# A depthwise-convolution gate on one core: the statistics of a group norm taken three units ahead, with their averages at other pairs

## The chip, the cores and the metric

The kernel runs on one core of one Trainium2 chip. The time is device microseconds of one execution. The core has five engines with a program each: TensorE (PE; its weight loads are PEld), VectorE (DVE), ScalarE (ACT), GpSimd (POOL) and SyncE (SP, which here only issues transfers). They meet through semaphores. Sixteen DMA engines move data between the chip's memory (HBM) and the core's memory (SBUF); TensorE writes to PSUM.

## The reference

The input x is 32 images of 112 x 112 with 96 channels. Each image is normalized in 32 groups of 3 neighbouring channels (over height, width and the 3 channels), convolved with a 5 x 5 depthwise kernel, and the result gates the normalized input, to which x is added.

```
def _gn(v, G=32, eps=1e-5):
    g = v.reshape(B_, H_, W_, G, C_ // G)
    m = jnp.mean(g, axis=(1, 2, 4), keepdims=True)
    s = jnp.var(g, axis=(1, 2, 4), keepdims=True)
    return ((g - m) / jnp.sqrt(s + eps)).reshape(v.shape)

def _L0_conv_ref(x, kernel, alpha, bias):
    conv = lax.conv_general_dilated(x, kernel[:, :, None, :], window_strides=(1, 1), padding='SAME',
                                    dimension_numbers=('NHWC', 'HWIO', 'NHWC'), feature_group_count=ch)
    gate = conv * alpha[0, 0] + bias[0, 0]
    return gate * x + x

x = x + _L0_conv_ref(_gn(x), L0_conv_kernel, L0_conv_alpha, L0_conv_bias)
```

## The kernel before

A unit is one group of 3 channels for 16 of the 32 images, so there are 64 units. A unit is cut into 12 jobs (4 strips of rows times 3 channels), which are handled two at a time: 6 pairs, p = 0 to 5. In memory a unit lies as three chunks of 896 KB, chunk c for the pairs 2c and 2c + 1. Five units have a place in SBUF (`X_SLOTS`), and the normalized unit g has two.

What each engine does, in the order of its own program:

- **SP** loads the first five units. Then, for each unit u, it goes through store(u-1, 1), load(u+4, 0), store(u-1, 2), load(u+4, 1), in every second unit the convolution's taps, store(u, 0), load(u+4, 2). A store waits until GpSimd has added the second pair of its chunk, a load waits until the store of what lay in its place has landed. One wait holds up everything behind it.
- **VectorE** takes the statistics of a unit, 16 instructions (line 228), one an image; the first of them waits for all three chunks. When TensorE has averaged them over the partitions, `subtract_mean`, `square_offsets` and `sum_squares` (lines 239 to 252, 4 instructions) make the variance's input; when TensorE has averaged that and ScalarE has taken the root, lines 257 to 276 (5 instructions) make scale and shift. Between these stand the six gates of unit u (line 284), each of which waits for its pair's convolution and reads it from PSUM.
- **TensorE** convolves pair after pair (line 378, 32 matrix multiplications for a pair). Those for the lower half of a pair stand in the call for the next pair, so `convolve(p + 1)` completes pair p. PSUM holds three pairs: `convolve(p)` waits for the gate of pair p - 3. Between them stand the averages (line 345), the means and the squares, each in two halves, one ahead of a `convolve` and one behind it.
- **ScalarE** normalizes the next unit into g (line 199, 16 instructions), takes the root (line 192) and scales the taps (line 186). Normalizing unit u+1 waits for its scale and shift and for the gates of unit u-1.
- **GpSimd** adds each gated pair to x in place (line 462), which is what is stored.

While unit u is gated, VectorE makes the coefficients of unit u+2 (`near`) and takes the first statistics of unit u+3 (`far`).

Of the kernel before, what the change touches and what calls it, by code (L numbers as in the profile page):

```python
# [25 lines left out]
UNIT_IMAGES = 16  # L26
UNITS_PER_GROUP = IMAGES // UNIT_IMAGES
UNITS = GROUPS * UNITS_PER_GROUP
# [22 lines left out]
def build(nc, x_in, taps_in, masks_in, alpha_in, bias_in, matrices_in, out):  # L51
# [5 lines left out]
    with ExitStack() as ctx:  # L57
# [161 lines left out]
        def _(dve):  # L219
            STEPS = 6  # L220

            def statistics(u, images):
                slot = u % X_SLOTS
                for b in images:
                    if b == 0:
                        for c in range(CHUNKS):
                            dve.wait_ge(x_loaded[slot][c], (u // X_SLOTS + 1) * 16)
                    last = nc.vector.bn_stats(moments[:, u % 2, b].rearrange("p e n -> p (e n)"),  # L228
                                              x[:, slot, :, b, :])
                    if b == UNIT_IMAGES - 1:  # L230
                        last.then_inc(moments_ready, 1)

            def step_done(u, n):
                dve.wait_ge(dve_step, u * STEPS + n)
# [15 lines left out]
            def sum_squares(u):  # L250
                step_done(u, 2)
                nc.vector.tensor_reduce(square_sum[:], moments[:, u % 2, :, :, 0:3:2], AXIS.XY,  # L252
                                        ALU.add).then_inc(square_sum_ready, 1)
# [20 lines left out]
            def find_shift(u):  # L274
                step_done(u, 6)
                nc.vector.scalar_tensor_tensor(shift[:, u % 2], mean_ps, -1.0, rstd[:, u % 2],  # L276
                                               ALU.mult, ALU.mult).then_inc(coefficients_ready, 1)

            def gate(u, p):
                pair = u * PAIRS + p  # L280
                dve.wait_ge(pair_convolved, pair + 1)
                if pair >= T_SLOTS:
                    dve.wait_ge(pair_added, pair - T_SLOTS + 1)  # L283
                nc.vector.scalar_tensor_tensor(  # L284
                    t[:, pair % T_SLOTS],
                    conv[pair % PSUM_PAIRS][:, :, :, 0:PATCHES].rearrange("p n b j -> p (n b) j"),
                    bias_plus_one[:, 0:1],
                    g[:, u % G_SLOTS, 2 * p:2 * p + 2, :, 1:1 + PATCHES].rearrange("p n b j -> p (n b) j"),
                    ALU.add, ALU.mult).then_inc(pair_gated, 1)
# [10 lines left out]
            for u in range(2):  # L300
# [6 lines left out]
                newton_correction(u)  # L307
                correct_rstd(u)
                find_shift(u)
            statistics(2, range(0, 9))  # L310

            for u in range(UNITS):
                near, far = u + 2, u + 3
                gate(u, 0)
                if near < UNITS:
                    statistics(near, range(9, 12))
                gate(u, 1)
                if near < UNITS:
                    statistics(near, range(12, 16))
                gate(u, 2)  # L320
                if far < UNITS:
                    statistics(far, range(0, 2))
                gate(u, 3)
                if near < UNITS:
                    subtract_mean(near)
                    square_offsets(near)
                    sum_squares(near)
                gate(u, 4)
                if far < UNITS:
                    statistics(far, range(2, 5))  # L330
                gate(u, 5)
                if far < UNITS:
                    statistics(far, range(5, 9))
                if near < UNITS:
                    invert_root(near)
                    newton_product(near)
                    newton_correction(near)
                    correct_rstd(near)
                    find_shift(near)

        @block.tensor
        def _(pe):
# [18 lines left out]
            def average_squares(u, half):  # L361
                if half == 0:
                    pe.wait_ge(square_sum_ready, u + 1)
                else:
                    pe.wait_ge(half_averaged, 2 * u + 2)
                for into in range(2):
                    last = average(into, half, 1, var_ps, square_sum, half == 0, half == 1)
                last.then_inc(var_ready if half else half_averaged, 1)
# [71 lines left out]
                    average_squares(u, half)  # L440
            for u in range(UNITS):
                for p in range(PAIRS):
                    if 2 <= u + 1 < UNITS and p == 0:
                        average_squares(u + 1, 0)
                    if u + 2 < UNITS and p == 4:
                        average_means(u + 2, 0)
                    convolve(u * PAIRS + p)
                    if 2 <= u + 1 < UNITS and p == 0:
                        average_squares(u + 1, 1)
                    if u + 2 < UNITS and p == 4:  # L450
                        average_means(u + 2, 1)
            convolve(UNITS * PAIRS)

        @block.gpsimd
# [128 lines left out]
```

## Time and profile before

| | before |
|---|---|
| time, median of 3 runs (lowest to highest) | 1093.99 us (1093.96 to 1094.96) |
| the profiled execution: its time, its span | 1094.77 us, 1093.0 us |
| TensorE busy | 950.8 us (87%) |
| VectorE busy | 940.9 us (86%) |
| GpSimd busy | 805.5 us (74%) |
| ScalarE busy | 659.1 us (60%) |
| share of the DMA engines' time in the main queue | 90.4%, 360.67 MB |
| granted TensorE clock, mean | 0.998 |

The span runs from the first instruction to the last. A busy time is the union of an engine's instructions. The DMA share is the time that packets took, over 16 engines; it is a mean over the start, where loads alone run, the middle, and an end in which stores alone are left.

### The profile page before, as it was taken

Reading aid. Unit: us, or ns where it says so; the run is one execution under the profiler, and the core shown is the slowest. Engines: PE = TensorE matmul, PEld = TensorE weight load, DVE = VectorE, ACT = ScalarE, POOL = GpSimd, SP = SyncE. Lnnn points to the kernel's source line nnn. Section 1 sums busy time; section 2 is a strip of 40 time slices with the busy share of each in tenths; the row PEclk is TensorE's granted clock in tenths of the full one; section 3 lists DMA queues with packets and bytes.
Section 4 is the critical chain, followed back from the end, with each engine's and each line's share of the span. In section 5 each row is a group of like instructions: output and inputs, shape, how many; then the busy total and the mean of one; then the engine's idle time right before and its main releaser. Section 6 shows DMA issues by size and latency. Waiting matters only on the chain.

```text
span 1093.0 us, 32329 instructions
## 1 busy us (share of the span) xinstructions
PE 950.8 (87%) x13824; PEld 660.2 (60%) x13824; DVE 940.9 (86%) x1989; ACT 659.1 (60%) x1186; POOL 805.5 (74%) x388
## 2 busy tenths in 40 slices
PE   0889889889889889889889889889889889899897
PEld 0556656566656566556566566656566566666564
DVE  5798898898898898898898898898898898898873
ACT  3565665665765665765665765665755655755661
POOL 0377777777777777777777777777777777777787
PEclk9999999999999999999999999999999999999999
DMA  9599999999999999999999999999999999999744
GB/s 356 215 348 351 339 346 340 344 345 348 344 346 339 348 344 347 342 344 343 348 344 347 344 343 337 350 353 337 350 338 339 348 353 340 344 345 336 278 170 203
DMA packets 60624, 362.73 MB, mean 332 GB/s; under 512 B 7105, under 2 KB 11329, under 8 KB 60481
## 3 DMA queue, kind: packets, MB, share of 16 engines
q1 hardware_dynamic: 60480, 360.67, 90.4%
q8 instruction: 108, 1.77, 0.6%
q14 instruction: 36, 0.29, 0.1%
HBM read 184.49 MB, written 176.16 MB: 330 GB/s over the span
## 4 chain that ended last, share of the span: by engine, by line
DVE 51%; PE 34%; issue 14%; DMA 1%; DVEq 0%; SPq 0%; POOLq 0%; POOL 0%; ACT 0%
DVE moments L228 33%; PE conv L378 31%; DVE t L284 13%; PE averages L345 3%; DVE scratch L261 1%; DVE scratch L266 1%; DVE rstd L271 1%; DVE rstd_raw L257 1%; DMA x<-x_in 1%; DVEq L283 0%; DVE shift L276 0%; POOLq L57 0%; POOL x L462 0%; SPq L123 0%; DVE square_sum L252 0%
## 5 line engine op out<-in xcount | busy, mean ns | idle before, releaser
L462 POOL TENSOR_TENSOR x<-x,t 128x896 f32<-128x896 f32 x384 | 805.3, 2097 | 283.0 <-DVE t L284 282.9
L378 PE MATMUL conv<-g,weights 64*64 64x448 f32 (+1 forms) x12288 | 938.2, 450 | 18.8 <-DVE t L284 18.8
L378 PEld LDWEIGHTS conv<-g,weights 64*64 64x64 f32 x12288 | 631.2, 133 | 277.3 <-issue 114.1
L199 ACT ACTIVATE g<-x,shift,rstd 128x336 f32<-128x336 f32 x1024 | 580.8, 661 | 161.5 <-DVE shift L276 161.5
L284 DVE SCALAR_TENSOR_TENSOR t<-conv,bias_plus_one,g 128x896 f32<-128x896 f32 x384 | 439.5, 1145 | 118.9 <-PE conv L378 118.9
L228 DVE BATCH_NORM_STATS2 moments<-x 128x6 f32<-128x336 f32 x1024 | 447.7, 496 | 4.2 <-DMA x<-x_in 4.2
L192 ACT ACTIVATE std<-averages,eps 128x16 f32<-128x16 f32 x64 | 17.6, 275 | 235.5 <-PE averages L345 235.5
L345 PE MATMUL averages<-moments,matrices 64*64 64x16 f32 x1024 | 49.6, 209 | 113.9 <-DVE moments L228 113.7
L345 PEld LDWEIGHTS averages<-moments,matrices 64*64 64x64 f32 x1024 | 45.3, 136 | 144.6 <-DVE moments L228 121.0
L186 ACT ACTIVATE weights<-taps,tap_scale 128x504 f32<-128x504 f32 x96 | 61.4, 705 | 0.0
L345 PEld LDWEIGHTS averages<-square_sum,matrices 64*64 64x64 f32 x512 | 40.4, 133 | 2.9 <-DVE square_sum L252 2.0
L345 PE MATMUL averages<-square_sum,matrices 64*64 64x16 f32 x512 | 35.2, 193 | 1.9 <-DVE square_sum L252 1.8
L257 DVE RECIPROCAL rstd_raw<-std 128x16 f32<-128x16 f32 x64 | 15.1, 236 | 2.5 <-ACT std L192 2.5
L252 DVE TENSOR_REDUCE square_sum<-moments 128x16 f32<-128x64 f32 x64 | 14.1, 220 | 2.2
L239 DVE TENSOR_TENSOR scratch<-moments,averages 128x32 f32<-128x32 f32 x64 | 12.5, 195 | 2.9 <-PE averages L345 2.9
L247 DVE SCALAR_TENSOR_TENSOR moments<-scratch,offset 128x32 f32<-128x32 f32 x64 | 13.0, 203 | 2.2
L261 DVE SCALAR_TENSOR_TENSOR scratch<-averages,rstd_raw 128x16 f32<-128x16 f32 x64 | 11.7, 182 | 2.2
L266 DVE SCALAR_TENSOR_TENSOR scratch<-scratch,rstd_raw 128x16 f32<-128x16 f32 x64 | 11.7, 182 | 2.2
L271 DVE SCALAR_TENSOR_TENSOR rstd<-scratch,rstd_raw 128x16 f32<-128x16 f32 x64 | 11.1, 174 | 2.2
L276 DVE SCALAR_TENSOR_TENSOR shift<-averages,rstd 128x16 f32<-128x16 f32 x64 | 11.1, 174 | 2.2
L239 DVE TENSOR_TENSOR offset<-moments,averages 128x32 f32<-128x32 f32 x64 | 11.8, 184 | 0.0
L186 ACT ACT_TABLE_LOAD x1 | 1.3, 1283 | 12.8 <-DMA taps<-taps_in 12.8
(10 smaller groups left out, 5.9 us busy)
## 6 DMA issues: line engine op xcount, KB each, us to landing
x<-x_in SPq DMA_DIRECT2D x192, 896.0 KB, 7.9
out<-x SPq DMA_DIRECT2D x192, 896.0 KB, 4.9
taps<-taps_in SPq DMA_DIRECT2D x32, 252.0 KB, 8.0
matrices<-matrices_in SPq DMA_DIRECT2D x1, 64.0 KB, 4.1
masks<-masks_in SPq DMA_DIRECT2D x1, 1.5 KB, 3.9
alpha<-alpha_in SPq DMA_DIRECT2D x1, 0.5 KB, 4.2
bias<-bias_in SPq DMA_DIRECT2D x1, 0.5 KB, 5.1
```

What stands on the lines that cost most here:

```text
L186: last = nc.scalar.activation(blocks[:, :, :, 0:MAIN], taps[:, slot], ACT.Copy, scale=tap_scale[:, variant:variant + 1])
L199: last = nc.scalar.activation(g[:, u % G_SLOTS, :, b, 1:1 + PATCHES], x[:, u % X_SLOTS, :, b, :], ACT.Identity, scale=rstd[:, u % 2, b:b + ...
L228: last = nc.vector.bn_stats(moments[:, u % 2, b].rearrange("p e n -> p (e n)"), x[:, slot, :, b, :])
L239: last = nc.vector.tensor_tensor(into, moments[:, u % 2, :, :, 1], mean_ps.unsqueeze(2).to_broadcast([P, UNIT_IMAGES, 2]), ALU.subtract)
L257: nc.vector.reciprocal(rstd_raw[:], std[:]).then_inc(dve_step, 1)
L261: nc.vector.scalar_tensor_tensor(newton_a, var_ps, EPS, rstd_raw[:], ALU.add, ALU.mult).then_inc(dve_step, 1)
L266: nc.vector.scalar_tensor_tensor(newton_b, newton_a, -0.5, rstd_raw[:], ALU.mult, ALU.mult).then_inc(dve_step, 1)
L271: nc.vector.scalar_tensor_tensor(rstd[:, u % 2], newton_b, 1.5, rstd_raw[:], ALU.add, ALU.mult).then_inc(dve_step, 1)
L284: nc.vector.scalar_tensor_tensor(t[:, pair % T_SLOTS], conv[pair % PSUM_PAIRS][:, :, :, 0:PATCHES].rearrange("p n b j -> p (n b) j"), bias ...
L345: return nc.tensor.matmul(columns[into * HALF:(into + 1) * HALF], matrices[inputs, matrix, :], values[inputs], start=start, stop=stop)
L378: return nc.tensor.matmul(conv[pair % PSUM_PAIRS][into * HALF:(into + 1) * HALF, j, :, first:last], weights[inputs, u // UNITS_PER_GROUP % ...
L462: nc.gpsimd.tensor_tensor(xp, xp, tp, ALU.add).then_inc(pair_added, 1)
```

## The change

The statistics of unit u+3 are all taken while unit u is gated, instead of 9 of them there and 7 during the next unit. Before the first unit, all 16 of unit 2 are taken. `subtract_mean`, `square_offsets` and `sum_squares` of unit u+2 follow the gate of pair 2 instead of 3; the root's five instructions stand ahead of the gate of pair 5 instead of behind it. On TensorE, the means are averaged around `convolve` of pair 3 instead of 4, and the squares around that of pair 5 instead of pair 0 of the next unit. SP, ScalarE and GpSimd keep their order.

```diff
-            statistics(2, range(0, 9))
+            statistics(2, range(UNIT_IMAGES))
...
                 gate(u, 0)
-                if near < UNITS:
-                    statistics(near, range(9, 12))
+                if far < UNITS:
+                    statistics(far, range(0, 3))
                 gate(u, 1)
-                if near < UNITS:
-                    statistics(near, range(12, 16))
+                if far < UNITS:
+                    statistics(far, range(3, 6))
                 gate(u, 2)
-                if far < UNITS:
-                    statistics(far, range(0, 2))
-                gate(u, 3)
                 if near < UNITS:
                     subtract_mean(near)
                     square_offsets(near)
                     sum_squares(near)
+                if far < UNITS:
+                    statistics(far, range(6, 8))
+                gate(u, 3)
+                if far < UNITS:
+                    statistics(far, range(8, 11))
                 gate(u, 4)
                 if far < UNITS:
-                    statistics(far, range(2, 5))
-                gate(u, 5)
-                if far < UNITS:
-                    statistics(far, range(5, 9))
+                    statistics(far, range(11, 14))
                 if near < UNITS:
                     invert_root(near)
...
                     find_shift(near)
+                gate(u, 5)
+                if far < UNITS:
+                    statistics(far, range(14, 16))
...
                 for p in range(PAIRS):
-                    if 2 <= u + 1 < UNITS and p == 0:
-                        average_squares(u + 1, 0)
-                    if u + 2 < UNITS and p == 4:
+                    if u + 2 < UNITS and p == 3:
                         average_means(u + 2, 0)
+                    if u + 2 < UNITS and p == 5:
+                        average_squares(u + 2, 0)
                     convolve(u * PAIRS + p)
-                    if 2 <= u + 1 < UNITS and p == 0:
-                        average_squares(u + 1, 1)
-                    if u + 2 < UNITS and p == 4:
+                    if u + 2 < UNITS and p == 3:
                         average_means(u + 2, 1)
+                    if u + 2 < UNITS and p == 5:
+                        average_squares(u + 2, 1)
```

On VectorE, from the gate of pair 0 of unit 1 on (conv0, conv1 and conv2 are the three PSUM places, so the gates of pairs 0, 1, 2 and 3 read conv0, conv1, conv2, conv0; `x_loaded4` are the chunks of unit 4, three units ahead), there stood before:

```order
L284 SCALAR_TENSOR_TENSOR t<-conv0,bias_plus_one,g 128x896 [waits pair_added,pair_convolved]
L228 BN_STATS moments<-x 128x6 x3
L284 SCALAR_TENSOR_TENSOR t<-conv1,bias_plus_one,g 128x896 [waits pair_added,pair_convolved]
L228 BN_STATS moments<-x 128x6 x4
L284 SCALAR_TENSOR_TENSOR t<-conv2,bias_plus_one,g 128x896 [waits pair_added,pair_convolved]
L228 BN_STATS moments<-x 128x6 [waits x_loaded4_2,x_loaded4_1,x_loaded4_0]
L228 BN_STATS moments<-x 128x6
L284 SCALAR_TENSOR_TENSOR t<-conv0,bias_plus_one,g 128x896 [waits pair_added,pair_convolved]
L239 TENSOR_TENSOR scratch<-moments,averages 128x32 [waits mean_ready]
```

and there stands now:

```order
L284 SCALAR_TENSOR_TENSOR t<-conv0,bias_plus_one,g 128x896 [waits pair_added,pair_convolved]
L228 BN_STATS moments<-x 128x6 [waits x_loaded4_2,x_loaded4_1,x_loaded4_0]
L228 BN_STATS moments<-x 128x6 x2
L284 SCALAR_TENSOR_TENSOR t<-conv1,bias_plus_one,g 128x896 [waits pair_added,pair_convolved]
L228 BN_STATS moments<-x 128x6 x3
L284 SCALAR_TENSOR_TENSOR t<-conv2,bias_plus_one,g 128x896 [waits pair_added,pair_convolved]
L239 TENSOR_TENSOR scratch<-moments,averages 128x32 [waits mean_ready]
L239 TENSOR_TENSOR offset<-moments,averages 128x32
L247 SCALAR_TENSOR_TENSOR moments<-scratch,offset 128x32 [waits dve_step]
L252 TENSOR_REDUCE square_sum<-moments 128x16 [waits dve_step]
L228 BN_STATS moments<-x 128x6 x2
L284 SCALAR_TENSOR_TENSOR t<-conv0,bias_plus_one,g 128x896 [waits pair_added,pair_convolved]
```

The wait for unit 4's chunks moved from behind the gate of pair 2 to behind that of pair 0, and the use of the averages from behind the gate of pair 3 to behind that of pair 2.

On TensorE, the place in unit 0 around the averages of the means (`averages<-moments`; the matrix multiplications of two pairs stand mixed in each call, and the one that waits for `pair_gated` begins a call), there stood before, from the call for pair 3 on:

```order
L378 MATMUL conv<-g,weights 64x16x28 [waits pair_gated]
L378 MATMUL conv<-g,weights 64x16x28 [waits half_convolved]
L378 MATMUL conv<-g,weights 64x16x28 x3
L378 MATMUL conv<-g,weights 64x16x28 [waits half_convolved]
L378 MATMUL conv<-g,weights 64x16x28 x2
L378 MATMUL conv<-g,weights 64x16x14 x8
L345 MATMUL averages<-moments,matrices 64x16 [waits coefficients_ready,moments_ready]
L345 MATMUL averages<-moments,matrices 64x16 x3
L378 MATMUL conv<-g,weights 64x16x28 [waits pair_gated]
```

and there stands now, from the means ahead of the call for pair 3 to the squares ahead of that for pair 5:

```order
L347 MATMUL averages<-moments,matrices 64x16 [waits coefficients_ready,moments_ready]
L347 MATMUL averages<-moments,matrices 64x16 x3
L380 MATMUL conv<-g,weights 64x16x28 [waits pair_gated]
...
L347 MATMUL averages<-moments,matrices 64x16 [waits half_averaged]
L347 MATMUL averages<-moments,matrices 64x16 x3
L380 MATMUL conv<-g,weights 64x16x28 [waits pair_gated]
...
L347 MATMUL averages<-square_sum,matrices 64x16 [waits square_sum_ready]
L347 MATMUL averages<-square_sum,matrices 64x16
L380 MATMUL conv<-g,weights 64x16x28 [waits pair_gated]
```

The means moved ahead of the call for pair 3 (lines from 340 on have numbers two higher now), and the squares, which stood at pair 0 of the next unit, follow a call later, ahead of pair 5.

## Rows read from the trace of the kernel before

**Rows 1.** The page, busy time of two engines and the main transfer queue.
```profile
PE 950.8 (87%) x13824; PEld 660.2 (60%) x13824; DVE 940.9 (86%) x1989; ACT 659.1 (60%) x1186; POOL 805.5 (74%) x388
q1 hardware_dynamic: 60480, 360.67, 90.4%
```

**Rows 2.** Waits, whole run: waiting engine and line, releaser: us in total, times, longest.
```profile
PE averages L345 <- DVE moments L228: 113.7, 64, 19.0
DVE t L284 <- PE conv L378: 118.9, 138, 3.5
DVE moments L228 <- DMA x<-x_in: 4.2, 1, 4.2
SPq L123 <- DMA out<-x: 5.3, 12, 1.0
```

**Rows 3.** Timeline of VectorE: start us, us, what [idle before, releaser].
```profile
502.34 1.15 DVE L284 SCALAR_TENSOR_TENSOR t<-conv,bias_plus_one,g 128x896 f32<-128x896 f32 x1
...
505.69 1.73 DVE L228 BATCH_NORM_STATS2 moments<-x 128x6 f32<-128x336 f32 x4
...
510.33 1.15 DVE L284 SCALAR_TENSOR_TENSOR t<-conv,bias_plus_one,g 128x896 f32<-128x896 f32 x1 [1.04 <-PE conv L378]
511.40 0.19 DVE L239 TENSOR_TENSOR scratch<-moments,averages 128x32 f32<-128x32 f32 x1
...
511.96 0.22 DVE L252 TENSOR_REDUCE square_sum<-moments 128x16 f32<-128x64 f32 x1
512.77 1.15 DVE L284 SCALAR_TENSOR_TENSOR t<-conv,bias_plus_one,g 128x896 f32<-128x896 f32 x1 [0.58 <-PE conv L378]
...
518.79 1.15 DVE L284 SCALAR_TENSOR_TENSOR t<-conv,bias_plus_one,g 128x896 f32<-128x896 f32 x1
```

**Rows 4.** Timeline of TensorE in the same unit.
```profile
503.54 2.52 PE L378 MATMUL conv<-g,weights 64*64 64x448 f32 x32 [0.31 <-DVE t L284]
507.48 0.34 PE L345 MATMUL averages<-moments,matrices 64*64 64x16 f32 x5 [1.41 <-DVE moments L228]
```

**Rows 5.** Window, two units: stretch us, engines busy (x instructions), PEclk, DMA share, GB/s.
```profile
502.25:535.14 32.89, 29.45 (x439) 20.46 (x435) 29.24 (x63) 20.51 (x37) 25.16 (x12) 1.00 0.95 344
```

**Rows 6.** Timeline of ScalarE in the same unit.
```profile
502.46 9.07 ACT L199 ACTIVATE g<-x,shift,rstd 128x336 f32<-128x336 f32 x16 [3.50 <-DVE shift L276]
515.13 0.28 ACT L192 ACTIVATE std<-averages,eps 128x16 f32<-128x16 f32 x1 [3.59 <-PE averages L345]
```

**Rows 7.** Timeline of VectorE at the first gate and in the last units.
```profile
41.85 1.15 DVE L284 SCALAR_TENSOR_TENSOR t<-conv,bias_plus_one,g 128x896 f32<-128x896 f32 x1 [3.49 <-PE conv L378]
...
1045.05 1.15 DVE L284 SCALAR_TENSOR_TENSOR t<-conv,bias_plus_one,g 128x896 f32<-128x896 f32 x1
...
1060.19 1.15 DVE L284 SCALAR_TENSOR_TENSOR t<-conv,bias_plus_one,g 128x896 f32<-128x896 f32 x1 [0.25 <-PE conv L378]
```

**Rows 8.** The second add, the issues after it, and time to landing (median us, last).
```profile
505.86 2.09 POOL L462 TENSOR_TENSOR x<-x,t 128x896 f32<-128x896 f32 x1 [0.18 <-DVE t L284]
507.97 0.34 SPq L130 DMA_DIRECT2D out<-x  x1
508.56 1.77 SPq L123 DMA_DIRECT2D x<-x_in  x1
x<-x_in SPq DMA_DIRECT2D x192, 896.0 KB, 7.9
```

**Rows 9.** Windows, columns as in rows 5: loads alone at the start, then both.
```profile
12.00:38.00 26.00, 8.86 (x70) 5.65 (x74) 19.96 (x59) 17.42 (x29) 0.00 (x0) 1.00 1.02 420
514.53:520.01 5.48, 5.17 (x83) 3.98 (x74) 5.34 (x14) 3.19 (x6) 3.66 (x2) 1.00 1.01 376
507.68:509.05 1.37, 1.37 (x24) 0.91 (x24) 1.37 (x3) 1.37 (x3) 0.76 (x2) 1.00 0.57 227
509.05:513.16 4.11, 4.11 (x73) 3.22 (x68) 2.42 (x7) 2.48 (x5) 3.20 (x2) 1.00 1.00 349
511.79:513.16 1.37, 1.37 (x30) 1.05 (x26) 0.75 (x3) 0.00 (x0) 1.37 (x1) 1.00 1.01 325
```

## The prediction

> **What bounds the kernel now.** The first thing to look at is the busy time of each engine and of the transfer queue [rows 1]. VectorE and TensorE are both at 86 to 87%, the 16 DMA engines at 90.4%, and none is full, so the bound has to be read from the waits. The waits [rows 2] show two of about the same size that face each other: VectorE's gates wait 118.9 us for the convolution, and TensorE's averages wait 113.7 us for VectorE's statistics (19.0 of it in one wait, for the very first statistics).
>
> One unit in the middle of the run shows how. On VectorE [rows 3] the gate of pair 0 starts at 502.34 and that of the next unit at 518.79: a unit is 16.45 us. The gates of pairs 3 and 4 wait, 1.04 and 0.58 us, and nothing else does, so VectorE has 16.45 - 1.62 = 14.83 us of work of its own per unit. On TensorE [rows 4] the averages at the fifth pair wait 1.41 us, until the last four statistics of unit u+2, which stand behind the gate of pair 1 in VectorE's queue, end at 507.42 [rows 3]. Another 0.31 us is a wait for a gate. TensorE's own work is 16.45 - 1.72 = 14.73 us; the window of two units shows it as busy for 29.45 [rows 5]. So both engines need 14.7 to 14.8 us, and the unit takes 16.45 because each stands still for the other once: statistics late, so averages late, so the convolutions behind them in TensorE's order late, so the gates late.
>
> The third party is the DMA. In two units, which hold one load of taps, its engines are busy 0.95 of 32.89 us [rows 5], that is 31.25 us or 15.62 per unit, at 344 GB/s: 11.31 MB, 5.66 per unit. Today that hides with 0.83 us to spare: VectorE waits for a load only once, at the start, for 4.2 us [rows 2].
>
> **The change part by part.**
>
> *The averages' wait.* All 16 statistics of unit u+2 now stand in the order before the gate of pair 0 of unit u, and the averages of u+2 are asked for at the fourth pair. When TensorE comes to them, their statistics have ended a pair or more earlier. The 1.41 us go. The squares' input is ready four short VectorE instructions after the gate of pair 2, 511.40 to 512.18 in the old place [rows 3], 0.8 us. TensorE asks for it before the convolution of pair 5, and has that of pair 4 to do from the end of pair 3's, the same event that lets the gate of pair 2 start: 2.5 us for a pair [rows 4] against 1.07 + 0.8 = 1.9 on VectorE. No wait is put in. The root on ScalarE is needed at 1.07 + 3 x 0.41 = 2.3 us after the gate of pair 4 starts; it is 0.28 us long, and ScalarE has 3.59 us of idle time ahead of it [rows 6]. Normalizing (9.07 us) is now let go by the gate of pair 5 instead of the shift, and has the rest of the unit for it.
>
> *Instructions.* The number of each kind is unchanged. Ahead of the first gate VectorE does 7 more statistics, 7 x 0.41 = 2.9 us; that gate waited 3.49 us for the convolution [rows 7], which hides them; without that cover they would cost 2.9 us once. No DMA issue moves in SP's own order.
>
> *Without the mutual wait* a unit would take VectorE's 14.83 us. What is late next is the transfer: 15.62 us of DMA work do not fit in 14.83. This is where I put the bound.
>
> *The load that is asked for earlier.* The first statistic of unit u+3 waits for all three chunks of that unit, and now stands behind the gate of pair 0 instead of pair 2, about 5 us earlier (the gate of pair 0 starts at 502.34, that of pair 2 when those four statistics are through, near 507.4). Queued behind it on VectorE are the gate of pair 1, thus the add, thus the next store. The last chunk's load is issued at 508.56 [rows 8] and lands 7.9 us later by the median, near 516.5; the new place of the statistic is at 518.79 + 1.07 = 519.9. So 3.4 us remain, where there were some 8.4. A unit that is 1.6 us shorter takes most of that, and the missing 0.8 us of DMA time per unit takes the rest within a few units. From then on the statistics wait for the load once a unit, and the DMA sets the pace.
>
> *What the DMA can do when it never rests* is the one number that no row shows over whole units. From above: a stretch with share 1.00 and the slowest mix, 509.05 to 513.16, moves 349 GB/s, which makes 5.66 / 0.349 = 16.2 us a unit [rows 9]. From below: 514.53 to 520.01 moves 376 at share 1.01, which makes 15.05. I take 15.62, from the busy share of whole units, because those hold loads and stores in the proportion that stays; the idle part sits in short pauses between one burst and the next (share 0.57 from 507.68 to 509.05 [rows 9]), which a queue with work in it closes. SP, which holds a load back until the store before it in that slot has landed, should now wait there: 5.3 us in all today [rows 2]. When that store has landed, the next store is normally queued already, so I expect no new pause from it.
>
> A rule speaks about this ceiling. The Trainium skill (HBM Reference, Specifications (TRN2)) says that a core streaming alone measures about 425 GB/s, bounded by its 16 DMA engines, and that about 358 GB/s is the share with both cores of a pair at work. The trace agrees with the first figure for loads alone, 420 GB/s at share 1.02 before any store [rows 9], and differs from it where loads and stores alternate. By 425 a unit's transfers would take an estimated 13.3 us and would not bound; by 358 an estimated 15.8.
>
> **The sum**, against the profiled execution (span 1093.0, own time 1094.77, 0.8 above the median of 1093.99). Units 2 to 59, for which loads are still issued: 58 x (16.45 - 15.62) = 48.1 us. Earliness of the loads that is used up once: between 0 and 3.4, I take 1.7. Unit 60 has no load to wait for and drops to 14.83: 1.6. Unit 61 took 15.14 (1045.05 to 1060.19 [rows 7]), has no statistics left and drops to TensorE's 14.7: 0.4. Together 51.8 us off 1094.0: **1042 us**. With 15.05 per unit the first term is 81 and the time 1009; with 16.2 it is 14.5 and the time 1076.
>
> **Rivals.** *The computing engines stay the bound.* If the DMA moves more as soon as more is asked, the unit falls to VectorE's 14.83: 61 x 1.62 + 0.4 = 99 us off, 995; TensorE's 14.73 is so close that I allow 0.05 a unit for their meeting, 998. For it speaks the 420 GB/s for loads alone. Against it: in the stretches that have both and a share of 1.0 the rate is 349 and 376, and the mix of loads and stores does not change. Chance 0.08. The 425 GB/s of the Trainium skill's HBM Reference belong to this case.
>
> *The DMA is full already, and the earlier wait costs.* The ring is: store of chunk 0, load of chunk 2, landing, three statistics (1.24), gate of pair 1 (1.15), add (0.2 + 2.1 [rows 8]), next store. Outside the landing it holds these 4.7 us and the 0.6 from a store's issue to its load's, so it reaches 16.45 us only when a landing takes 11.2 us instead of 7.9. That needs a full queue that moves less than 5.66 MB in 16.45 us, 344 GB/s. A piece of 1.4 us at share 1.01 goes down to 325 [rows 9]; at 335 on average a unit takes 16.9 us and the time is 1094 + 58 x 0.45 - 3 = 1117. Against it: the 4.1 us around that piece come to 349. Chance 0.08 slower, and 0.04 that it ends where it was.
>
> *The change does not do what it says*: the averages could find another wait, for the squares or the root. The margins above are 0.6 and over 1 us, and any wait under 0.8 us a unit would hide behind the DMA. It is inside the forecast.
>
> **How the numbers follow.** The forecast, DMA-bound between 15.05 and 16.2 us a unit, has 0.80 and spans 1009 to 1076; the computing bound has 0.08 (998), no gain 0.04, slower 0.08. The range is 1006 to 1078, the two bounds with 2 to 3 us for the one-time terms. A difference of 0.2% (2.2 us) is about what can be told from none. Faster by more than that: 0.80 + 0.08 = 0.88; within it 0.04; slower 0.08.
>
> **What the profile after would show.** TensorE's averages wait for statistics only ahead of the first convolutions, under 40 us instead of 113.7; the gates' wait for the convolution falls far below 118.9. In their place the statistics (line 228) wait for loads about 0.8 us a unit, 40 to 50 us in all; SP's loads wait for stores for far longer than 5.3 us; the DMA share of a middle stretch is 0.99 or more, near 362 GB/s; the unit is 15.6 us. If the statistics hardly wait and the unit is 14.9, the first rival is right; if the share is 1.0 at 344 GB/s or less, the second. The prediction is wrong if the DMA's time per byte at full load differs from that of today's busy time, in either direction.

## The result and the profile after

The changed kernel takes 1005.81 us (median of 4 runs, 1002.18 to 1008.67), the kernel before 1094.14 on the same chip (1093.96 to 1094.96): a ratio of 0.919 [0.9159, 0.922]. The profiled execution took 1005.59 us, its span is 1003.8. It is faster, as forecast, and by more: 1042 us were predicted. (In the experiments, two of four executions with fourteen statistics ahead and one of four with the computing cut were disturbed and are left out of their times and ratios, but the only trace of the kernel with its computing cut is of that one.)

From the page of the changed kernel: busy time of the engines and of the main queue, the shares of the chain that ended last, and the transfers' median time to landing (last number, us).

```profile
PE 944.1 (94%) x13824; PEld 613.9 (61%) x13824; DVE 932.1 (93%) x1989; ACT 659.8 (66%) x1186; POOL 803.8 (80%) x388
q1 hardware_dynamic: 60480, 360.67, 94.1%
DVE 54%; DMA 27%; issue 7%; POOL 6%; PE 4%; SPq 0%; POOLq 0%; DVEq 0%; ACT 0%
x<-x_in SPq DMA_DIRECT2D x192, 896.0 KB, 7.7
out<-x SPq DMA_DIRECT2D x192, 896.0 KB, 7.2
```

The work is that of [rows 1], but VectorE and TensorE are at 93 and 94% now. The same packets in a span 89 us shorter would be 90.4% x 1093.0 / 1003.8 = 98.4% of it; they are 94.1%. So the DMA engines were busy for less time with the same bytes: 988 us before, 945 now. That is the first sign of what went otherwise than predicted.

Its waits, whole run (us in total, times, longest):

```profile
DVE moments L228 <- DMA x<-x_in: 23.1, 24, 4.0
DVE t L284 <- PE conv L380: 17.9, 17, 1.4
PE averages L347 <- DVE moments L228: 27.3, 2, 19.2
PE conv L380 <- DVE t L284: 12.4, 45, 1.1
PE averages L347 <- DVE square_sum L252: 9.2, 21, 0.9
SPq L123 <- DMA out<-x: 332.4, 173, 4.2
```

Against [rows 2]: the averages' wait fell from 113.7 us to 27.3, all of it ahead of the first gate, and the gates' wait for the convolution from 118.9 to 17.9. In their place the statistics wait for loads, 23 times in the middle of the run, 19.1 us together, and SP's loads wait for stores.

VectorE through one unit and into the next (start us, us, what, [idle before, releaser]):

```profile
507.26 1.14 DVE L284 SCALAR_TENSOR_TENSOR t<-conv,bias_plus_one,g 128x896 f32<-128x896 f32 x1
...
511.83 1.13 DVE L284 SCALAR_TENSOR_TENSOR t<-conv,bias_plus_one,g 128x896 f32<-128x896 f32 x1
512.88 0.20 DVE L239 TENSOR_TENSOR scratch<-moments,averages 128x32 f32<-128x32 f32 x1
...
513.45 0.22 DVE L252 TENSOR_REDUCE square_sum<-moments 128x16 f32<-128x64 f32 x1
513.58 0.91 DVE L228 BATCH_NORM_STATS2 moments<-x 128x6 f32<-128x336 f32 x2
...
521.88 1.13 DVE L284 SCALAR_TENSOR_TENSOR t<-conv,bias_plus_one,g 128x896 f32<-128x896 f32 x1
524.18 1.33 DVE L228 BATCH_NORM_STATS2 moments<-x 128x6 f32<-128x336 f32 x3 [1.17 <-DMA x<-x_in]
```

From 507.26 to 521.88, where [rows 3] had 16.45 us with two waits, a unit takes 14.62 us and no wait stands in it. The next one has the wait for a load, behind the gate of pair 0, where the prediction looked for it; but only about every third unit has one. The gates of pair 0 in unit 10 and in unit 55 give the mean, (866.88 - 192.49) / 45 = 14.99 us a unit; the units below are all worked out in this way.

```profile
41.30 1.13 DVE L284 SCALAR_TENSOR_TENSOR t<-conv,bias_plus_one,g 128x896 f32<-128x896 f32 x1
192.49 1.14 DVE L284 SCALAR_TENSOR_TENSOR t<-conv,bias_plus_one,g 128x896 f32<-128x896 f32 x1
866.88 1.13 DVE L284 SCALAR_TENSOR_TENSOR t<-conv,bias_plus_one,g 128x896 f32<-128x896 f32 x1
```

Windows of the changed kernel, columns as in [rows 5]:

```profile
200.00:300.00 100.00, 98.26 (x1454) 63.29 (x1450) 97.53 (x208) 68.86 (x125) 84.34 (x42) 1.00 1.00 384
400.00:500.00 100.00, 96.61 (x1425) 61.52 (x1426) 95.19 (x205) 70.71 (x127) 83.16 (x40) 1.00 0.99 376
```

The DMA share is 0.99 to 1.00, as forecast, but at 376 to 384 GB/s (372 in the lowest of the 100 us windows from 200 to 900), not at 362. Summed over units 10 to 54, the packets' times keep the DMA engines busy for 14.9 us a unit here, where [rows 5] made it 15.62.

### The profile page after: what moved, and what is told of

Same layout as the page of the kernel before. It is cut to its first block, busy times and chain, and to the rows that moved or that the text cites. A ratio compares the mean times of both kernels' runs of the same rounds, so it can differ in the third digit from the quotient of the medians.

```text
span 1003.8 us, 32329 instructions
## 1 busy us (share of the span) xinstructions
PE 944.1 (94%) x13824; PEld 613.9 (61%) x13824; DVE 932.1 (93%) x1989; ACT 659.8 (66%) x1186; POOL 803.8 (80%) x388
## 3 DMA queue, kind: packets, MB, share of 16 engines
q1 hardware_dynamic: 60480, 360.67, 94.1%
## 4 chain that ended last, share of the span: by engine, by line
DVE 54%; DMA 27%; issue 7%; POOL 6%; PE 4%; SPq 0%; POOLq 0%; DVEq 0%; ACT 0%
DVE moments L228 26%; DVE t L284 23%; DMA x<-x_in 15%; DMA out<-x 12%; POOL x L464 6%; PE conv L380 4%; DVE moments L247 1%; DVE scratch L261 1%; DVE scratch L266 1%; DVE rstd L271 1%; DVE rstd_raw L257 1%; DVE scratch L239 1%; DVE offset L239 0%; PE averages L347 0%; DVE square_sum L252 0%
## 5 line engine op out<-in xcount | busy, mean ns | idle before, releaser
L380 PE MATMUL conv<-g,weights 64*64 64x448 f32 (+1 forms) x12288 | 938.7, 450 | 15.4 <-DVE t L284 12.4
L380 PEld LDWEIGHTS conv<-g,weights 64*64 64x64 f32 x12288 | 581.1, 133 | 316.0 <-issue 191.0
L228 DVE BATCH_NORM_STATS2 moments<-x 128x6 f32<-128x336 f32 x1024 | 453.3, 496 | 24.2 <-DMA x<-x_in 23.1
L284 DVE SCALAR_TENSOR_TENSOR t<-conv,bias_plus_one,g 128x896 f32<-128x896 f32 x384 | 436.7, 1137 | 18.2 <-PE conv L380 17.9
L347 PEld LDWEIGHTS averages<-moments,matrices 64*64 64x64 f32 x1024 | 49.9, 136 | 39.0 <-issue 19.1
L347 PE MATMUL averages<-moments,matrices 64*64 64x16 f32 x1024 | 46.1, 204 | 27.4 <-DVE moments L228 27.3
L347 PEld LDWEIGHTS averages<-square_sum,matrices 64*64 64x64 f32 x512 | 31.7, 134 | 26.9 <-DVE square_sum L252 22.6
L257 DVE RECIPROCAL rstd_raw<-std 128x16 f32<-128x16 f32 x64 | 15.1, 236 | 2.5 <-ACT std L192 2.5
```

Of the source, the lines that this page charges most:

```text
L257: nc.vector.reciprocal(rstd_raw[:], std[:]).then_inc(dve_step, 1)
L284: nc.vector.scalar_tensor_tensor(t[:, pair % T_SLOTS], conv[pair % PSUM_PAIRS][:, :, :, 0:PATCHES].rearrange("p n b j -> p (n b) j"), bias ...
L347: return nc.tensor.matmul(columns[into * HALF:(into + 1) * HALF], matrices[inputs, matrix, :], values[inputs], start=start, stop=stop)
L380: return nc.tensor.matmul(conv[pair % PSUM_PAIRS][into * HALF:(into + 1) * HALF, j, :, first:last], weights[inputs, u // UNITS_PER_GROUP % ...
```

## The experiments

Two questions: what bounds the changed kernel, and why the same bytes cost the DMA less time. Kernels that were run together share their runs of the kernel before. Ratios are to it. A transfer is under way from its issue until it has landed.

**What the stores cost the changed kernel.** Each store writes only the first half of its chunk (half of the output is left out).

```diff
-                sp.dma_start(out[u, :, c, :],
+                sp.dma_start(out[u, :, c, 0:CHUNK_JOBS * JOB // 2],
```

> The changed kernel, but each store writes only the first half of its chunk (the rest of the output is left out), so a unit's transfers shrink by a quarter. Theory A (VectorE's own 14.62 us a unit is the floor, and the 0.37 us a unit above it in the changed kernel come from late loads): units of 14.62 us throughout, statistics never wait for a load after the first one, 982 to 986 us. Rival B (what is above 14.62 is the meeting of VectorE and TensorE): 1000 to 1006 us, units still near 15.0.

981.45 us, ratio 0.8971 [0.8957, 0.8984]; a unit is 14.63 us. One row of its waits and one window:

```profile
DVE moments L228 <- DMA x<-x_in: 4.2, 1, 4.2
```

```profile
400.00:500.00 100.00, 99.14 (x1480) 66.91 (x1476) 98.63 (x211) 70.42 (x128) 85.77 (x42) 1.00 0.83 291
```

As Theory A has it, with a quarter of the bytes gone only the wait at the start is left, and VectorE and TensorE are full. So 14.63 us is what the computing engines need, and late loads cost the changed kernel 1005.8 - 981.5 = 24 us. The wait goes on to TensorE: the waits for the squares (9.2 us) and for gates (12.4) shrink here to 1.8 and 0.5.

**The same cut in the kernel before.**

> The kernel before, but each store writes only the first half of its chunk (the rest of the output is left out), so a unit's transfers shrink by a quarter. Theory A (the kernel before was held by the wait of averages and gates for each other, not by transfers): units of 16.44 us, 1090 to 1094 us. Rival B (the transfers had a part in it): 1080 us or less.

1092.8 us, ratio 0.9983 [0.9974, 0.9993], a unit 16.45: Theory A. The kernel before was not bound by the DMA, and the mutual wait of VectorE and TensorE was its bound.

**Which part of the change counts.** First, the statistics run ahead, 14 of 16, the last two behind the gate of pair 0; averages and root stay at their old places.

```diff
-            statistics(2, range(0, 9))
+            statistics(2, range(0, 14))
...
                 gate(u, 0)
                 if near < UNITS:
-                    statistics(near, range(9, 12))
+                    statistics(near, range(14, 16))
```

> The kernel before with the averages where they were (means at the fifth pair, squares at the next unit's first), and only the statistics moved: 14 of 16 a unit ahead instead of 9, the last two behind the gate of pair 0. The first statistic of a unit stands behind the gate of pair 1, one gate later than in the changed kernel. Theory A (the gain comes from the statistics alone, which no longer hold up the averages): mutual wait gone, 985 to 1008 us, with fewer waits for loads than in the changed kernel. Rival B (the averages' places matter too): a wait of TensorE's averages or VectorE's gates of 0.5 us a unit or more remains, 1025 to 1060 us.

About 1018 us, ratio 0.9307 [0.9288, 0.9325], a unit 15.20. Between both expectations. Its waits:

```profile
PE averages L347 <- DVE moments L228: 27.0, 2, 18.9
PEld conv L380 <- ACT g L199: 20.5, 31, 0.7
```

The averages are served in time with two statistics behind, but TensorE now waits for g. Normalizing waits for the shift here (136.7 us in 64 waits), where in the changed kernel it waits for a gate, which fits coefficients that come later from averages at the old place.

Second, the changed kernel with every statistic one gate later (two of each unit behind the next unit's gate of pair 0).

```diff
                 gate(u, 0)
-                if far < UNITS:
-                    statistics(far, range(0, 3))
+                if near < UNITS:
+                    statistics(near, range(14, 16))
                 gate(u, 1)
                 if far < UNITS:
-                    statistics(far, range(3, 6))
+                    statistics(far, range(0, 3))
```

> The changed kernel with every statistic one gate later: 14 of 16 ahead, the last two behind the gate of pair 0, the first one (which waits for the unit's load) behind the gate of pair 1. Averages and root stand as in the changed kernel. Theory A (what is left above VectorE's 14.62 us a unit are loads that come 0.2 to 2 us late): the waits for loads shrink from 23 us to under 12, units nearer 14.7, 984 to 1000 us. Rival B (the DMA sets the mean pace at about 15 us a unit whatever the slack): the waits come back, 1002 to 1010 us.

1026.74 us, ratio 0.9385 [0.9371, 0.9399], a unit 15.35. Neither expectation. No statistic waits for a load in the middle of the run, but the averages wait again in every unit, up to 0.6 us each and 36 us in all behind the start:

```profile
PE averages L347 <- DVE moments L228: 63.3, 63, 19.2
```

Using the load later took away the wait for it and put back a part of the wait that the change removes: 15.35 - 14.62 = 0.73 us a unit. Third, the root alone, put back behind the gate of pair 5:

> The changed kernel with the root's five instructions back behind the gate of pair 5 and the two statistics after it. Theory A (with the root behind, ScalarE starts to normalize about 2 us later, and TensorE waits for g at the next unit's first pair): units of 15.1 to 15.3 us, alternating with the taps' scaling, 1010 to 1025 us. Rival B (ScalarE has idle time enough): 1000 to 1008 us, as the changed kernel.

1004.68 us, ratio 0.9194 [0.9172, 0.9217]: no difference, as Rival B has it, so the root's place gives nothing. The statistics alone, 14 of 16 ahead, brought 76 of the 88 us that the whole change brings (1094.2 to 1018). With the averages at their earlier place the same two statistics left behind make the averages wait; at the old place they do not. All 16 ahead with the averages at the old place was not run, so what the earlier averages add by themselves stays open.

**Order or pace.** The changed kernel with four more statistics a unit, into a tile that nobody reads, so that its new order runs at the old pace.

```diff
+                    more_work(far, range(0, 1))
...
+                    more_work(far, range(1, 2))
...
+                    more_work(far, range(2, 4))
```

> The changed kernel with four more statistics instructions a unit on VectorE, whose results nothing reads: 4 x 0.41 = 1.65 us, so a unit of VectorE's own takes 16.27 us, nearly the pace of the kernel before. Theory A (the DMA's time per byte depends on demand: with pauses in the queue it is 15.6 us a unit, without them 14.8): DMA busy 15.4 to 15.7 us a unit, time 1083 to 1090 us. Rival B (it depends on which instruction order meets which transfer, not on the pace): DMA busy 14.6 to 15.0 us a unit at the same time of 1083 to 1090 us.

1082.17 us, ratio 0.9889 [0.9872, 0.9905], a unit 16.26. Six units of it:

```profile
400.00:497.54 97.54, 89.91 (x1304) 54.69 (x1300) 96.30 (x211) 61.56 (x112) 75.52 (x37) 1.00 0.96 349
```

0.96 x 16.26 = 15.6 us of DMA time a unit again (15.5 summed over units 10 to 54), as Theory A has it; the time is 1 us below its range. Not the order makes the transfers cheaper, but the pace at which they are asked for.

**One transfer behind the other.** In the kernel before, each load waits until the store issued just ahead of it has landed.

```diff
+                if behind:
+                    sp.wait_ge(x_stored[behind[0] % X_SLOTS][behind[1]], (behind[0] // X_SLOTS + 1) * 16)
...
-                    load(ahead, 0)
+                    load(ahead, 0, (u - 1, 1))
```

> The kernel before, but each load also waits until the store issued just ahead of it has landed, so that no load stands in the queue behind a running store. Theory A (the DMA work of 15.62 us a unit holds about 1.5 us that arise where a load queued behind a store slows the store's last packets): the DMA share of a unit falls to 13.7 to 14.2 us of 16.45, the time stays at 1094 us plus or minus 10. Rival B (the packets' time belongs to the stores themselves): the share stays near 15.6 us a unit; the time then rises, since pauses are added, to 1100 to 1150 us.

1641.58 us, ratio 1.4997 [1.4974, 1.5019], a unit 25.87: far outside both. Its window:

```profile
400.00:500.00 100.00, 64.92 (x848) 40.37 (x840) 54.62 (x116) 41.02 (x74) 46.52 (x23) 0.88 0.71 222
```

The engines rest for 29% of the time, and are still busy for 0.71 x 25.87 = 18.4 us a unit, for the same bytes. With fewer transfers under way, each byte took more busy time.

**More loads ahead.** The changed kernel with six units' places instead of five (`X_SLOTS = 6`), which should take away the late loads.

> The changed kernel with six places for units in SBUF instead of five, so that a load is issued a unit earlier and its place's store has long landed. Theory A (late loads are jitter around a DMA pace just under 14.62): no wait for loads, SP's loads hardly wait for stores, 980 to 990 us. Rival B (the DMA sets the mean pace): the statistics still wait in the later units, once the extra unit of lead is used up, 998 to 1008 us. Rival C (loads that are queued behind stores at once, without SP's wait, slow the stores as in the kernel before): DMA at 15.5 us a unit, 1030 us or more.

1044.29 us, ratio 0.9545 [0.9524, 0.9567], a unit 15.80: 38 us slower than the changed kernel, in the range of Rival C. A window, and the landing of the stores from 200 to 850 us, with six places and then in the changed kernel:

```profile
400.00:500.00 100.00, 91.95 (x1336) 54.76 (x1332) 89.81 (x195) 62.27 (x112) 76.97 (x38) 1.00 1.00 351
```

```profile
out<-x SPq DMA_DIRECT2D x123, 896.0 KB, 10.1
```

```profile
out<-x SPq DMA_DIRECT2D x130, 896.0 KB, 7.3
```

The share is 1.00 and the rate only 351 GB/s (345 to 369 in the windows from 200 to 900 us, 357 on the mean from 200 to 850). Where SP issues stores and loads shows what is different. In the kernel with six places, and then in the changed kernel:

```profile
506.24 0.44 SPq L130 DMA_DIRECT2D out<-x  x1
510.10 0.33 SPq L123 DMA_DIRECT2D x<-x_in  x1
510.48 0.44 SPq L130 DMA_DIRECT2D out<-x  x1
```

```profile
508.72 0.34 SPq L130 DMA_DIRECT2D out<-x  x1
510.04 0.33 SPq L123 DMA_DIRECT2D x<-x_in  x1
512.89 0.34 SPq L130 DMA_DIRECT2D out<-x  x1
```

With six places the pair has long been added when SP comes to its store, so the store follows its load at once, 0.38 us behind; in the changed kernel it waits for the add, 2.85 us. By the issues and landings in the trace the store of 510.48 is the fourth transfer of 896 KB under way, as is every store from unit 10 to 54, and such stores take 10.1 us by the median instead of the changed kernel's 7.3.

**The DMA alone.** The changed kernel with its computing cut: the convolution for 8 of 16 images, gate and add for a quarter of each pair, the statistics over a third of the jobs (most of the result is left out); all transfers stay.

> The changed kernel with the computing made light: the convolution over 8 of 16 images, gate and add over a quarter of each pair, statistics over a third of the jobs (so most of the result is left out), all transfers and waits as they were. No engine has more than 11 us a unit, so the unit is what the transfers need. Theory A (with a full queue the DMA needs 14.6 to 15.0 us a unit, so it stands right beside VectorE's 14.62): 14.4 to 15.0 us a unit, 965 to 1010 us. Rival B (13.4 to 14.0 us, the sum of loads and stores that run alone): 900 to 950 us. Rival C (15.6 us, the busy time of the kernel before): 1040 us or more.

1036 us (1030.44 to 1042.39), ratio 0.9472 [0.9423, 0.9521]: slower with less to compute, between the ranges of Theory A and Rival C. In its profiled execution, which took 1050.97, a unit is 16.31 us, longer than any of the three has it. A window of that:

```profile
400.00:500.00 100.00, 60.37 (x1296) 53.85 (x1296) 41.00 (x188) 63.09 (x115) 23.81 (x36) 0.80 0.98 349
```

**At most three transfers.** That makes the number of transfers under way the suspect. In the next kernels SP holds a store back until the load before the last one has landed, so that no fourth is issued.

```diff
+            loads = []
             def load(u, c):
+                loads.append((u, c))
...
             def store(u, c):
                 slot = u % X_SLOTS
+                if len(loads) > 3 * X_SLOTS + 1:
+                    v, k = loads[-2]
+                    sp.wait_ge(x_loaded[v % X_SLOTS][k], (v // X_SLOTS + 1) * 16)
                 sp.wait_ge(pair_added, ...)
```

The kernel with its computing cut, and this wait:

> The light kernel of e7 (most of the result left out), with one wait more on SP: a store also waits until the load before the last one has landed, as a load already waits for the store before the last one. At most three transfers are then under way instead of four. Theory A (with four under way the packets slow each other; with three the DMA does a unit in 14.6 to 15.0 us): 14.4 to 15.2 us a unit, 960 to 1000 us. Rival B (the number under way makes no difference to the rate): 15.6 us a unit or more, 1030 us or more.

975.9 us, ratio 0.892 [0.89, 0.8941], a unit 15.00: Theory A. A wait was added, and 60 us went:

```profile
400.00:500.00 100.00, 65.46 (x1402) 58.94 (x1406) 45.55 (x208) 67.19 (x122) 26.16 (x40) 0.80 0.99 375
```

TensorE's granted clock is 0.80 in both, a mean of its two levels over the window, so that isn't it. With most of the computing gone a unit still takes the 15.0 us of the changed kernel (14.99): that is the pace of its transfers with three under way, and it bounds the changed kernel. The changed kernel with the wait:

> The changed kernel with the same wait more on SP. Theory A (what the changed kernel loses above 14.62 us a unit comes in the stretches in which four transfers are under way): units nearer 14.62, 985 to 1000 us. Rival B (the number makes no difference): 1002 to 1012 us, or more if the wait itself makes pauses in the queue.

1003.22 us, ratio 0.9153 [0.913, 0.9175], a unit 15.06: no difference that can be told, and in the range of Rival B. There was little to take away. In the changed kernel 50 of 135 stores begin as a fourth transfer (units 10 to 54), but a fourth is under way for only 3% of the time. Six places with the wait:

> The changed kernel with six places in SBUF and the same wait more on SP. Theory A (six places were slower because SP had four transfers under way nearly always): 980 to 1005 us, with few waits for loads. Rival B (six places are slower for another reason, such as which addresses meet): 1035 us or more.

**985.19 us (983.27 to 987.7), ratio 0.9004 [0.8985, 0.9023]**, a unit 14.63, as Theory A has it: the fastest kernel here that does the whole work. Its waits, a window, and its stores' landing:

```profile
DVE moments L234 <- DMA x<-x_in: 4.2, 1, 4.2
SPq L126 <- DMA out<-x: 332.0, 171, 3.3
SPq L136 <- DMA x<-x_in: 278.8, 152, 4.0
```

```profile
400.00:500.00 100.00, 99.17 (x1486) 67.09 (x1482) 98.62 (x212) 70.44 (x128) 85.81 (x42) 1.00 0.99 379
```

```profile
out<-x SPq DMA_DIRECT2D x131, 896.0 KB, 7.1
```

SP waits for landings instead, and behind the start VectorE waits for no load: the 24 us of late loads are nearly all back. But the transfers have not become faster than the computing. Here are the issue of the last chunk of unit 6 and the first statistic of that unit, and the same for unit 60:

```profile
63.11 0.43 SPq L126 DMA_DIRECT2D x<-x_in  x1
87.32 1.32 DVE L234 BATCH_NORM_STATS2 moments<-x 128x6 f32<-128x336 f32 x3
...
865.62 0.33 SPq L126 DMA_DIRECT2D x<-x_in  x1
877.38 0.91 DVE L234 BATCH_NORM_STATS2 moments<-x 128x6 f32<-128x336 f32 x2
```

These chunks landed at 72.2 and at 872.8, so the lead of the load over its use shrinks from 15.1 us to 4.6. From unit 10 to 55 a unit's load lands every 14.8 us, and a unit is computed in 14.63. (With six places and no such wait it lands every 15.9 us, and the lead, 14.4 us at unit 6, is gone at unit 17.) So the wait brings the transfers' pace from 15.9 to 14.8 us, and the sixth place gives a lead that lasts to the end of this run. At last the kernel before with this wait, to see whether a fourth transfer made its DMA time long:

> The kernel before with the wait of e10 on SP: a store also waits until the load before the last one has landed. The time should stay at 1094 us, since transfers do not bound it; what is read is the DMA's busy time of a unit, 15.6 us in the kernel before. Theory A (the 15.6 holds stretching that comes from a fourth transfer under way): 14.6 to 15.1 us a unit, share 0.89 to 0.92. Rival B (it comes from the pauses: each time the queue has run dry the engines start in step again and stores and loads slow each other): 15.4 to 15.7 us, share 0.94 to 0.96.

1094.4 us, ratio 0.9998 [0.9989, 1.0008]: Rival B's share, and the window shows what [rows 5] showed:

```profile
400.00:500.00 100.00, 89.69 (x1320) 62.28 (x1316) 89.01 (x189) 61.55 (x111) 76.49 (x38) 1.00 0.95 344
```

No fourth transfer was there to be taken away: none of 135 stores begins as one in the kernel before. What it has is the other thing, fewer than three for 57% of the time. How the transfers slow each other in Rival B is not shown by this.

**All together.** From units 10 to 54 of each trace: the mean number of 896 KB transfers under way and how many stores began as the fourth, counted from issues and landings, and the busy time of the DMA engines, the sum of the packets' times over 16. Landing times are medians.

| kernel | unit, us | landing of load, store, us | under way | stores begun as fourth | DMA busy, us a unit |
|---|---|---|---|---|---|
| before, load after store | 25.87 | 6.0, 8.0 | 1.6 | 0 of 134 | 18.4 |
| before, three at most | 16.45 | 7.9, 5.0 | 2.4 | 0 of 135 | 15.7 |
| changed, more statistics | 16.26 | 7.7, 5.1 | 2.4 | 0 of 135 | 15.5 |
| changed, one gate later | 15.35 | 7.7, 5.9 | 2.7 | 0 of 135 | 15.0 |
| changed | 14.99 | 7.6, 7.3 | 3.0 | 50 of 135 | 14.9 |
| computing cut, three at most | 15.00 | 7.4, 7.1 | 3.0 | 0 of 135 | 14.9 |
| six places, three at most | 14.63 | 7.5, 7.1 | 3.0 | 0 of 133 | 14.6 |
| computing cut (profiled execution) | 16.31 | 8.3, 10.3 | 3.5 | 135 of 135 | 16.0 |
| six places | 15.80 | 8.2, 10.1 | 3.5 | 134 of 134 | 15.7 |

In the two kernels with six places the loads fall behind the computing, so that fewer bytes move in a unit than elsewhere: 5.59 and 5.62 MB instead of about 5.67.

## Why the prediction was right, and where it failed

- *The averages' wait*: right. The 1.41 us a unit are gone, nothing is left of the wait but the start, and leaving two statistics behind brings a part of it back. The squares wait in 21 cases (9.2 us), where none was forecast; with the late loads gone 1.8 us remain, so the wait follows from those.
- *Instructions*: right. The first gate starts at 41.30 instead of 41.85 [rows 7]; seven more statistics ahead of it cost nothing.
- *The load that is asked for earlier*: right in kind and place. The statistics wait for loads behind the gate of pair 0, 19.1 us after the start's wait of 4.0. They wait in 23 units and not in every one, and 40 to 50 us were forecast.
- *Without the mutual wait*: "15.62 us of DMA work do not fit in 14.83. This is where I put the bound" is the step that failed, with *What the DMA can do when it never rests*, which took 15.62 "from the busy share of whole units". That the transfers would be the bound was right: the DMA share is 0.99 to 1.00, and with the computing cut and three under way a unit is still 15.00 us. The size was wrong, since the busy time of before was not work that stays. Asked for faster, the same 5.66 MB keep the engines busy for 14.9 us, and a unit takes 14.99. The window at share 1.01 in [rows 9], 376 GB/s and 15.05 us, told the rate better than the mean over whole units did. By the issues and landings in the trace of before, 2.6 transfers were under way in it, 2.3 in the window with 349 and 1.8 in the one with 325: pieces so short are only a hint, but the prediction did not look at this number.
- *The sum*: its first term, 58 x (16.45 - 15.62) = 48.1 us, is 83.0 by the gates of pair 0 in both traces. The small terms, 3.7 us together in the forecast, are 6.2: 0.6 at the first gate and 3.6 in units 0 and 1, where 1.7 was taken, 0.8 in unit 60 instead of 1.6, and 1.2 in unit 61 instead of 0.4. In all they are 89.2 us of span instead of 51.8, and 34.9 of the difference is the first term.
- *The rivals*: "the computing engines stay the bound", 998 us, is near in time, but is not what happened, for the transfers set the pace. Its condition, that the DMA moves more as soon as more is asked, did come true, and was given too small a chance. VectorE's own unit is 14.62 us, not 14.83 (the four short instructions take 0.70 us instead of 0.8, and the gate 1.05 instead of 1.07, which is part of it), and late loads add 24 us to what that makes. With them removed the kernel is at 981 to 985. The rival in which the DMA is full already falls: the kernel before hardly changed (0.17%) when a quarter of its bytes went.

The Trainium skill (HBM Reference, Specifications (TRN2)) gives 425 GB/s for a core that streams alone and 358 as the share with both cores at work. Loads and stores in turns measured less than the first: 376 to 382 from 200 to 850 us with about three transfers under way, and 346 and 357 with about 3.5, no more than the second though no run here used a second core.

What is shown: one wait on SP, which takes the fourth transfer away, brings the pace of the loads with six places from 15.9 to 14.8 us a unit, and the kernel with its computing cut from 1036 to 975.9 us. The wait also changes which loads and stores meet, and no run parts that from their number. That fewer than three cost more too is a row of kernels in which the pace differs as well, and only the one with loads behind stores was made for it. Why a byte keeps an engine busy for longer in either case stays open, and with it why the busy time of before was 15.62; the views of the trace show how long packets took, and not what held them.

## What to carry to other kernels

A DMA busy share below 1 is not so much work plus so much rest, and should not be used as a floor by itself. A stretch at full share with the same mix of loads and stores is a better source of the rate, but only with the same number of transfers under way: at share 0.98 or more the changed kernel and its variants moved from 345 to 387 GB/s in windows of 100 us.

Where two engines wait for one another once a unit, the input has to be ready when the other engine asks for it. Two statistics of sixteen left behind gave back 0.73 us a unit with the averages asked for early, and made no such wait with the averages asked for a pair later.

More buffers can make transfers slower by letting too many of them out. It is worth trying a cap on the number under way together with the buffers, since here neither the sixth place (1044 us) nor the cap (1003) helped the changed kernel alone, and both together gave 985. The lead that a buffer gives is used up when the transfers' pace stays slower than the computing, so by these numbers the gain of the sixth place would not grow in a longer run; none was made.

## What the runs showed of the hardware

- In one queue with loads and stores of 896 KB in turns, DMA engines at share 0.97 to 1.00 moved 341 to 369 GB/s in windows of 100 us with about 3.5 transfers under way, and at share 0.98 to 1.01 they moved 370 to 387 with about three.
- The busy time of the DMA engines for nearly the same bytes is not fixed: 18.4 us a unit with 1.6 transfers under way, 15.5 to 15.7 with 2.4, 14.6 to 14.9 with 3.0 and 15.7 to 16.0 with 3.5.
- A kernel with its computing cut was slower (1036 us) than one with more waits on its transfers (975.9), at the same granted clock of 0.80.
